# Attention in phases of four heads and 512 queries, with maxima over bank pairs and rows placed by DMA

## The chip, the cores and the metric

One core of a Trainium2 chip runs one program. The metric is device time in microseconds (us). The engines work on their own and are tied by semaphores: TensorE (PE: matmuls, with weight loads, PEld, shown apart), VectorE (DVE), ScalarE (ACT), GpSimd (POOL), and SyncE (SP), which here only issues DMAs.

## What is computed

Four pairs of an attention-like layer and an MLP-like layer on 1024 tokens of width 256. The two layers that the change touches are the first two: causal attention with 16 heads of width 16 over all 1024 tokens. The first one, cut to what matters (the second does the same with other projections):

```
qn = _layernorm(rotary(q * scale)); kn = _layernorm(rotary(k * scale))
scores = einsum('bhqd,bhkd->bhqk', qn, kn) / sqrt(hd)
scores = where(causal, scores, finfo.min)
w = softmax(scores, axis=-1)
a = einsum('bhqk,bhkd->bhqd', w, v)
out = a.transpose(0, 2, 1, 3).reshape(B, C, Dm) @ Wo + bo
```

## The kernel before

The program is a row of stages, each with a block per engine. `attention_stage` runs twice, with the tags at0 and at1. `split_stage` ahead of it writes queries and keys as three bf16 parts to DRAM, and reads them back (`read_stack`, 12 DMAs of 128 KB a group) as stacks `qs` and `ks` with 96 rows for each head, so that one matmul over 96 rows gives scores at nearly full precision. The 16 heads form 4 groups of 4 (`GH`); a group is g, a head in it j.

Softmax needs the maximum of each query over its keys. The stage finds it first, in the layout queries by keys: for each head and each tile qt of 128 queries, `max_chunk` (L581) makes the scores against up to 512 keys in one bank of PSUM, and VectorE reduces them to one number a query (`reduce_chunk`). Chunks on the diagonal are reduced by L709 together with a mask `later`, whole chunks by L712. There are 12 chunks a head. `split_max` turns the 8 maxima a query of a head into three bf16 parts (L717 to L721), `max_rows` turns these on TensorE (eight transposes of 128x3, L589), and ScalarE copies the result, 3 rows by 1024, into rows 96 to 98 of `qs` (`place_max`, L655). Rows 96 to 98 of `ks` are ones, so the second product of scores, over 99 rows, comes out with the maximum subtracted.

That second product is in the layout keys by queries. A step is 512 queries (qc) against 128 keys (kt), and has four units, one for each head. `scores` (L604) makes a unit, ScalarE takes the exponential (L669) into one of 8 buffers, GpSimd zeroes what lies above the diagonal (L697), and `values` (L621) multiplies the four units of a step by the values of four heads at once, in 4x32 columns. A group has 12 steps, 48 units.

TensorE issues in the order of the program. Group 0's maxima are made alone. After that the units of group g and the chunks of group g+1 alternate by a list (`interleave`), and the last group has no chunks beside it. PSUM holds three banks for maxima (`SB`), two for units (`TB`; five in the last group, where the three are free), one for the turned maxima and two for sums. A unit waits until ScalarE has read the unit two before it, a chunk until VectorE has read the chunk three before it. A group's first unit waits until the rows of all four heads are placed.

Of the kernel before, what the change touches and what calls it, by code (L numbers as in the profile page):

```python
# [24 lines left out]
MP = 3  # L25
# [480 lines left out]
MAX_CHUNKS = [(qt, c) for qt in range(T) for c in range(qt // 4 + 1)]  # L506

STEPS = [(qc, kt) for qc in range(NC) for kt in range((qc + 1) * CH // P)]
PER_HEAD = len(MAX_CHUNKS)
NMAX, NEXP, NST = GH * PER_HEAD, GH * len(STEPS), len(STEPS)  # L510


TURN_LAG, PLACE_LAG = 6, 2


def interleave(lead=1.05):

    chunk = [min(CH, (qt + 1) * P - c * CH) for qt, c in MAX_CHUNKS] * GH  # L520
    unit = [(qc + 1) * CH - max(qc * CH, kt * P) for qc, kt in STEPS for _ in range(GH)]
    chunks, heads, n = [[] for _ in unit], [[] for _ in unit], 0
    for u in range(NEXP):
        while n < NMAX and (u == NEXP - 1 or sum(chunk[:n + 1]) <= lead * sum(unit[:u + 1])):
            chunks[u].append(n)
            n += 1
    for j in range(GH):
        last = max(u for u in range(NEXP) if PER_HEAD * (j + 1) - 1 in chunks[u])
        heads[min(last + TURN_LAG, NEXP - 1)].append(j)
    return chunks, heads  # L530
# [6 lines left out]
def attention_stage(nc, ctx, m, tag, v_all, oT):  # L537
# [12 lines left out]
    SB, TB = 3, 2  # L550
    with ExitStack() as tmp:
# [6 lines left out]
        mx = sb("mx", [P, T, 2])  # L558
        nm = sb("nm", [P, T])
        rest = sb("rest", [P, T])  # L560
        mst = sb("mst", [P, GH, T, 4], BF16)
        later = sb("later", [P, CH])
        scores_ps = pb("scores", [P, SB + TB, CH])
        ps_s = scores_ps[:, 0:SB, :]
        ps_m = pb("ps_m", [P, N], BF16)
        ps_v = pb("ps_v", [P, 2, CH])
        block = tmp.enter_context(nc.Block())
        ROWS = STK + MP

        def unit_bank(u, last):  # L570
# [4 lines left out]
        def _(pe):
            def max_chunk(g, n, first):
                j, (qt, c) = n // len(MAX_CHUNKS), MAX_CHUNKS[n % len(MAX_CHUNKS)]
                if not (first and n < SB):
                    pe.wait_ge(s_red, g * NMAX + n - SB + 1)
                n_keys = min(CH, (qt + 1) * P - c * CH)  # L580
                pe.matmul(ps_s[:, n % SB, 0:n_keys], qs[0:STK, g, j, qt * P:qt * P + P],  # L581
                          ks[0:STK, g, j, c * CH:c * CH + n_keys], start=True, stop=True).then_inc(s_full, 1)

            def max_rows(g, j, first=False):
                pe.wait_ge(m_split, g * GH + j + 1)
                if not (first and j == 0):
                    pe.wait_ge(m_placed, g * GH + j)
                for qt in range(T):
                    ins = pe.transpose(ps_m[STK:STK + MP, qt * P:qt * P + P], mst[:, j, qt, 0:MP], m.identb[:])  # L589
                ins.then_inc(m_trans, 1)  # L590

            def scores(g, u, first, last):
                j, (qc, kt) = u % GH, STEPS[u // GH]
                if u == 0:
                    pe.wait_ge(m_placed, g * GH + GH)
                banks = TB + SB if last else TB
                if last and TB <= u < banks:
                    pe.wait_ge(s_red, (g + 1) * NMAX)
                elif not (first and u < TB):
                    behind = TB if u < TB else banks  # L600
                    pe.wait_ge(exp_done, g * NEXP + u - behind + 1)
                lo = max(qc * CH, kt * P)
                n = (qc + 1) * CH - lo
                pe.matmul(unit_bank(u, last)[:, 0:n], ks[0:ROWS, g, j, kt * P:kt * P + P], qs[0:ROWS, g, j, lo:lo + n],  # L604
                          start=True, stop=True).then_inc(st_full, 1)

            def values(g, s, first):
                qc, kt = STEPS[s]
                lo = max(qc * CH, kt * P)
                n = (qc + 1) * CH - lo  # L610
                last = kt == (qc + 1) * CH // P - 1
                if s == 0:
                    if not first:
                        pe.wait_ge(pv_evac, g * NC)
# [1528 lines left out]
```

## Time and profile before

| | |
|---|---|
| median of 3 runs | 1034.68 us (1032.92 to 1036.53) |
| the profiled execution | 1038.35 us, of which the span is 1036.6 us |
| TensorE, VectorE, ScalarE busy | 825.3, 662.0, 439.3 us |
| first attention stage, from its first matmul to its last | 92.1 to 256.9 us of the span |
| second attention stage | 398.9 to 563.0 us of the span |

A matmul's end is modelled, so the start of one and the start of the next tell more than its length. Idle time in brackets is that of the engine just ahead of an instruction, with what ended it.

### The profile page before, as it was taken

To read this page: it belongs to the slowest core of one execution; us is meant where nothing else is said; L and a number is where in the kernel's file an instruction comes from. 1 tells how busy PE (TensorE), PEld (TensorE's weight loads), DVE (VectorE), ACT (ScalarE), POOL (GpSimd) and SP (SyncE) were. 2 spreads that over 40 slices of the span, in tenths; PEclk is the share of its full clock that TensorE was granted. 3 is DMA by queue.
4 is the path that set the end of the run, shared out by engine and by line. 5 is a ranking of instruction groups with operands and counts; after the bars stand their busy time and mean duration, and the time that the engine had idled before them with its cause. 6 is when DMAs were issued, how large, how long until landed. Compare 5 with 4: busy or idle time off the path is not lost. (4 is left out here: it accounts for less than half of the span.)

```text
span 1036.6 us, 13091 instructions
## 1 busy us (share of the span) xinstructions
PE 825.3 (80%) x4290; PEld 507.2 (49%) x4290; DVE 662.0 (64%) x1738; ACT 439.3 (42%) x868; POOL 197.3 (19%) x356
## 2 busy tenths in 40 slices
PE   1525798999669976798988699666989999938797
PEld 1422223332558853233323579655556666627686
DVE  5687787780765477788862688745227774256575
ACT  4022267778332151377777453244112222224453
POOL 0533013323010022012322000010601222100053
PEclk9757599999979986599999899876999999969899
DMA  7106400000000056300000700089211111040001
GB/s 236 40 4 230 136 1 1 2 1 1 1 1 1 1 172 213 117 1 1 2 1 1 118 1 1 1 292 376 103 45 31 47 47 41 26 128 1 0 1 41
DMA packets 48568, 63.81 MB, mean 62 GB/s; under 512 B 11542, under 2 KB 33814, under 8 KB 48502
## 3 DMA queue, kind: packets, MB, share of 16 engines
q1 hardware_dynamic: 46630, 57.85, 18.1%
q0 software_dynamic: 1872, 5.13, 1.4%
q8 instruction: 35, 0.57, 0.2%
q14 instruction: 31, 0.25, 0.1%
HBM read 50.30 MB, written 15.51 MB: 63 GB/s over the span
## 5 line engine op out<-in xcount | busy, mean ns | idle before, releaser
L669 ACT ACTIVATE at1probs<-at1scores 128x512 f32<-128x512 f32 (+3 forms) x192 | 83.3, 510 | 28.4 <-PE at1scores L604 27.1
L669 ACT ACTIVATE at0probs<-at0scores 128x512 f32<-128x512 f32 (+3 forms) x192 | 83.3, 510 | 28.0 <-PE at0scores L604 26.7
L960 PE MATMUL f2ps<-gu_raw,f2xT_b 128*128 x184 | 82.9, 593 | 1.0 <-ACT f2xT_b L1035 1.0
L1053 ACT ACTIVATE f2sg<-f2ps 128x512 f32<-128x512 f32 x31 | 18.5, 597 | 137.1 <-PE f2ps L960 100.9
L581 PE MATMUL at1scores<-ks,qs 96*128 96x512 bf16 (+1 forms) x192 | 65.4, 382 | 11.3 <-DMA ks<-scratch 4.9
L581 PE MATMUL at0scores<-ks,qs 96*128 96x512 bf16 (+1 forms) x192 | 65.4, 382 | 11.3 <-DVE at0mx L709 4.6
L709 DVE CUSTOM_DVE_ANT_0 at0scores<-at0scores,at0later 128x128 f32<-128x128 f32 (+3 forms) x128 | 61.2, 505 | 11.7 <-PE at0scores L581 11.5
L709 DVE CUSTOM_DVE_ANT_0 at1scores<-at1scores,at1later 128x128 f32<-128x128 f32 (+3 forms) x128 | 61.2, 504 | 11.7 <-PE at1scores L581 11.5
L604 PE MATMUL at1scores<-qs,ks 99*128 99x512 bf16 (+3 forms) x192 | 57.6, 341 | 10.9 <-ACT at1probs L669 7.4
L604 PE MATMUL at0scores<-qs,ks 99*128 99x512 bf16 (+3 forms) x192 | 57.5, 340 | 10.9 <-ACT at0probs L669 7.4
L697 POOL TENSOR_SCALAR_AFFINE_SELECT at1probs<-at1probs 128x128 f32<-128x128 f32 x128 | 36.3, 292 | 126.6 <-ACT at1probs L669 124.5
L697 POOL TENSOR_SCALAR_AFFINE_SELECT at0probs<-at0probs 128x128 f32<-128x128 f32 x128 | 36.3, 292 | 126.2 <-ACT at0probs L669 124.1
L1129 DVE TENSOR_TENSOR f2h<-f2sg,f2ps 128x512 f32<-128x512 f32 x31 | 21.3, 686 | 60.1 <-ACT f2sg L1053 31.4
L1180 POOL DMA_INDIRECT rows_out<-xT,f2x_in x23 | 29.0, 1261 | 127.7 <-DVE xT L1117 127.7
L960 PEld LDWEIGHTS f2ps<-gu_raw,f2xT_b 128*128 128x128 f32 x184 | 34.8, 190 | 35.5 <-issue 34.4
L712 DVE TENSOR_REDUCE at1mx<-at1scores 128x1 f32<-128x512 f32 x64 | 44.1, 689 | 10.2 <-PE at1scores L581 9.9
L712 DVE TENSOR_REDUCE at0mx<-at0scores 128x1 f32<-128x512 f32 x64 | 44.1, 689 | 9.9 <-PE at0scores L581 9.5
L604 PEld LDWEIGHTS at1scores<-qs,ks 99*128 99x128 bf16 x192 | 16.9, 97 | 63.0 <-ACT at1probs L669 49.7
L604 PEld LDWEIGHTS at0scores<-qs,ks 99*128 99x128 bf16 x192 | 16.9, 97 | 62.6 <-ACT at0probs L669 50.5
L988 PE MATMUL f2ps<-dn_raw,xT 128*128 x184 | 43.7, 380 | 1.1 <-DVE xT L1117 1.1
L621 PE MATMUL at1ps_v<-at1probs,v_all 128*32 128x512 f32 (+3 forms) x384 | 43.6, 501 | 0.0
L621 PE MATMUL at0ps_v<-at0probs,v_all 128*32 128x512 f32 (+3 forms) x384 | 43.2, 497 | 0.0
(397 smaller groups left out, 1896.6 us busy)
## 6 DMA issues: line engine op xcount, KB each, us to landing
gu_raw<-in_L_ffn_w_gate_up SPq DMA_DIRECT2D x8, 1024.0 KB, 12.7
scratch<-parts SPq DMA_DIRECT2D x8, 768.0 KB, 4.1
qs<-scratch SPq DMA_DIRECT2D x48, 128.0 KB, 2.7
ks<-scratch SPq DMA_DIRECT2D x48, 128.0 KB, 2.7
dn_raw<-in_L_ffn_w_down SPq DMA_DIRECT2D x8, 512.0 KB, 12.2
f2x_in<-slots_in SPq DMA_DIRECT2D x23, 129.0 KB, 2.1
slots_in<-in_c_empty SPq DMA_DIRECT2D x1, 2944.0 KB, 17.3
traw<-in_L_ffn_w_gate_up SPq DMA_DIRECT2D x1, 2048.0 KB, 11.9
```

Source lines behind the costliest of these rows:

```text
L581: pe.matmul(ps_s[:, n % SB, 0:n_keys], qs[0:STK, g, j, qt * P:qt * P + P], ks[0:STK, g, j, c * CH:c * CH + n_keys], start=True, stop=True) ...
L604: pe.matmul(unit_bank(u, last)[:, 0:n], ks[0:ROWS, g, j, kt * P:kt * P + P], qs[0:ROWS, g, j, lo:lo + n], start=True, stop=True).then_inc( ...
L621: ins = pe.matmul(ps_v[32 * j:32 * j + 32, qc, CH - n:CH], v_all[:, g, kt, j, :], probs[:, u % NP, 0:n], start=(kt == 0), stop=last)
L669: act.activation(probs[:, u % NP, 0:n], unit_bank(u, last)[:, 0:n], ACT.Exp, scale=HD ** -0.5)\
L697: pool.affine_select(probs[:, u % NP, 0:P], probs[:, u % NP, 0:P], [[1, P]], ALU.is_ge, 0.0, base=0, channel_multiplier=-1).then_inc(maske ...
L709: dve.tensor_tensor_reduce(ps_s[:, n % SB, 0:n_keys], ps_s[:, n % SB, 0:n_keys], later[:, CH - n_keys:CH], 1.0, -3.0e38, ALU.add, ALU.max, ...
L712: dve.tensor_reduce(mx[:, qt, ch:ch + 1], ps_s[:, n % SB, 0:n_keys], AX.X, ALU.max).then_inc(s_red, 1)
L960: ins = pe.matmul(o, xT_b[:, a % 2, k, :], w, start=(k == 0), stop=(k == KD - 1))
L988: ins = pe.matmul(ps[:, 6, 0:D], hT[:, b % 2, f, :], w, start=(f == 0), stop=(f == FT - 1))
L1053: act.activation(sg[:, u % 2, :], ps[:, u % 2, :], ACT.Silu).then_inc(sgs, 1)
L1129: dve.tensor_tensor(h[:, u % 2, :], sg[:, u % 2, :], ps[:, 2 + u % 2, :], ALU.mult).then_inc(hs, 1)
L1180: pool.indirect_dma_start(ys[:, :], bass.IndirectOffsetOnAxis(ap=dest, axis=0), y[:, b % YS, :], None)\
```

## The change

Only `attention_stage` and its planning lists change. Maxima are made in phases of four heads and 512 queries (8 phases of 16 tiles). A tile's scores against all its keys, up to 1024, lie in a pair of banks, and the causal mask is added to the last 128 keys by a further matmul of two constants (`m.above`, `m.identb`). VectorE reduces a tile in one instruction. The split is done once a phase for all four heads, and so is the transpose, one of 128x48; ScalarE copies the 48 rows to SBUF and SP places them by four DMAs. There are two pair slots, used for tiles and transposes in turn. Units have three banks in every group, and sums one. The order on TensorE is one list over the whole stage: 21 tiles and the rows of phase 0 come first, and after each unit at most one more item follows while the maxima are less than 16,800 columns ahead (five after unit 15). On SP, the reads of groups 1 to 3 stand between the placements.

```diff
+PHASES = [(g, qc) for g in range(GROUPS) for qc in range(NC)]
+TILES = CH // P
+PER_PHASE = GH * TILES
+ROW_LAG, EARLY, LEAD = 2, 5, 4200
...
+    while taken < PER_PHASE + EARLY:
+        first.append(i)
...
+    for u in range(GROUPS * NEXP):
+        ahead -= queries_of(u)[1]
+        wanted = EARLY if u == PER_PHASE - 1 else ahead < LEAD * GH
+        while wanted and i < len(items):
...
+        ps_s = pb("ps_s", [P, 2, N])
+        ps_e = pb("ps_e", [P, TB, CH])
+        ps_v = pb("ps_v", [P, CH])
...
+            def max_unit(i, n):
...
+                for lo in range(0, keys, CH):
+                    hi = min(lo + CH, keys)
+                    pe.matmul(ps_s[:, i % 2, lo:hi], q, ks[0:STK, g, j, lo:hi], start=True, stop=(hi < keys))
+                pe.matmul(ps_s[:, i % 2, keys - P:keys], m.above[:], m.identb[:], start=False, stop=True)\
+                  .then_inc(s_full, 1)
+            def max_rows(i, p):
+                pe.wait_ge(m_split, p + 1)
+                free(i)
+                pe.transpose(turned, mst[:, p % 2].rearrange("p j i t -> p (j i t)"), m.identb[:]).then_inc(m_turned, 1)
...
+            def scores(u):
+                if j == 0 and kt == 0:
+                    pe.wait_ge(*rows_place(g * NC + qc))
+                if u >= TB:
+                    pe.wait_ge(exp_done, u - TB + 1)
...
+            def rows_out(p):
+                act.wait_ge(m_turned, p + 1)
+                act.activation(rows[:, p % 2, :], turned, ACT.Copy).then_inc(m_out, 1)
...
+                dve.tensor_reduce(mx[:, p % 2, j, t:t + 1], ps_s[:, i % 2, 0:keys_of(n)], AX.X, ALU.max).then_inc(s_red, 1)
...
+            def place(p):
+                g, qc = PHASES[p]
+                sp.wait_ge(m_out, p + 1)
+                for j in range(GH):
+                    src = rows[j * MP * TILES:(j + 1) * MP * TILES, p % 2, :]
+                    sp.dma_start(qs[STK:STK + MP, g, j, qc * CH:qc * CH + CH], src).then_inc(placed[p % 2], 16)
+            read_group(1)
+            place(0)
+            for n in range(2, 4):
+                sp.wait_ge(m.written[n], 16)
+            read_group(2)
+            place(1)
+            read_group(3)
+            for p in range(2, len(PHASES)):
+                place(p)
```

## Rows read from the trace of the kernel before

**Rows 1.** The page: busy time, share and count of each engine.
```profile
PE 825.3 (80%) x4290; PEld 507.2 (49%) x4290; DVE 662.0 (64%) x1738; ACT 439.3 (42%) x868; POOL 197.3 (19%) x356
```
**Rows 2.** Windows: stretch, length, busy time by engine, clock, DMA share, GB/s.
```profile
92.10:125.80 33.70, 24.20 (x81) 7.73 (x81) 27.48 (x101) 4.19 (x5) 0.81 (x2) 0.50 0.57 178
125.80:163.50 37.70, 34.11 (x225) 11.72 (x226) 29.42 (x100) 27.22 (x55) 9.10 (x32) 0.92 0.00 1
163.50:198.90 35.40, 31.79 (x225) 10.99 (x226) 28.93 (x100) 26.18 (x55) 9.11 (x32) 1.00 0.01 1
...
234.30:256.90 22.60, 21.60 (x144) 6.79 (x144) 0.00 (x0) 20.50 (x51) 8.96 (x32) 1.00 0.00 1
...
398.90:563.00 164.10, 143.91 (x896) 48.25 (x896) 114.80 (x401) 103.73 (x216) 36.85 (x130) 0.88 0.12 37
```
**Rows 3.** Timeline of the first stage's lead-in: start, length, engine, line, operation.
```profile
92.08 0.82 PE L581 MATMUL at0scores<-ks,qs 96*128 96x128 bf16 x3 [4.32 <-DMA ks<-scratch]
...
95.30 0.69 DVE L712 TENSOR_REDUCE at0mx<-at0scores 128x1 f32<-128x512 f32 x1
...
95.90 0.29 DVE L709 CUSTOM_DVE_ANT_0 at0scores<-at0scores,at0later 128x128 f32<-128x128 f32 x1
...
99.55 0.17 DVE L717 TENSOR_REDUCE at0nm<-at0mx 128x8 f32<-128x16 f32 x1
...
100.46 0.29 DVE L709 CUSTOM_DVE_ANT_0 at0scores<-at0scores,at0later 128x128 f32<-128x128 f32 x1
```
**Rows 4.** Timeline at the end of the lead-in.
```profile
125.67 1.28 ACT L669 ACT_TABLE_LOAD   x1
125.77 0.10 PEld L604 LDWEIGHTS at0scores<-qs,ks 99*128 99x128 bf16 x1 [1.46 <-DMA ks<-scratch]
```
**Rows 5.** Timeline of TensorE inside group 1.
```profile
186.14 1.06 PE L621 MATMUL at0ps_v<-at0probs,v_all 128*32 128x512 f32 x8
...
187.14 0.39 PE L604 MATMUL at0scores<-qs,ks 99*128 99x512 bf16 x1
...
187.36 0.27 PE L581 MATMUL at0scores<-ks,qs 96*128 96x256 bf16 x1
...
191.27 0.61 PE L589 MATMUL at0ps_m<-identb,at0mst 128*3 128x128 bf16 x8
...
191.81 0.34 PE L604 MATMUL at0scores<-qs,ks 99*128 99x384 bf16 x1
```
**Rows 6.** Timeline of VectorE where group 1 begins.
```profile
163.93 0.30 DVE L709 CUSTOM_DVE_ANT_0 at0scores<-at0scores,at0later 128x128 f32<-128x128 f32 x1 [2.29 <-PE at0scores L581]
```
**Rows 7.** Waits in group 1: who waited for whom, total, times, longest.
```profile
PEld at0scores L604 <- ACT at0probs L669: 13.5, 26, 1.4
ACT at0probs L669 <- PE at0scores L604: 8.2, 12, 1.5
...
PEld at0scores L581 <- DVE at0mx L709: 1.7, 5, 0.4
```
**Rows 8.** Groups by form in the first stage: busy, mean ns, idle before.
```profile
L655 ACT ACTIVATE qs<-at0ps_m 3x1024 bf16<-3x1024 bf16 x16 | 16.3, 1016 | 36.3 <-PE at0ps_m L589 36.0
...
L659 ACT ACTIVATE oT<-at0ps_v 128x512 f32<-128x512 f32 x8 | 4.9, 608 | 1.2 <-PE at0ps_v L621 1.1
```
**Rows 9.** SP's timeline (six DMA issues), and DMA issues with median time to landing.
```profile
96.30 3.76 SPq L401 DMA_DIRECT2D qs<-scratch  x6
...
qs<-scratch SPq DMA_DIRECT2D x48, 128.0 KB, 2.7
...
ident<-in_c_ident SPq DMA_DIRECT2D x1, 64.0 KB, 1.8
```
**Rows 10.** Windows around the stage's start and the clock's rise, columns as in the second group.
```profile
90.00:92.00 2.00, 0.00 (x0) 0.00 (x0) 0.00 (x0) 0.00 (x0) 0.00 (x0) 0.78 0.86 278
...
130.00:132.00 2.00, 2.00 (x7) 0.63 (x5) 1.81 (x7) 1.44 (x4) 0.85 (x4) 0.50 0.00 0
132.00:134.00 2.00, 1.85 (x13) 0.43 (x12) 1.09 (x4) 0.98 (x3) 0.44 (x3) 0.98 0.00 0
```

More of the change, by code:

```diff
@@ L502, in _ @@
             write(3)
[L506 to L530, printed above, removed]
@@ new lines, in interleave @@
+def interleave():
+    units = PER_PHASE * len(PHASES)
+    items = []
+    for n in range(units):
+        items.append(("unit", n))
+        p = (n - ROW_LAG + 1) // PER_PHASE - 1
+        if (n - ROW_LAG + 1) % PER_PHASE == 0 and p >= 0:
+            items.append(("rows", p))
+    items.append(("rows", len(PHASES) - 1))
+    ahead, i, taken = 0, 0, 0
+    first = []
+    while taken < PER_PHASE + EARLY:
+        first.append(i)
+        taken += items[i][0] == "unit"
+        ahead += keys_of(items[i][1]) if items[i][0] == "unit" else 0
+        i += 1
+    after = []
+    for u in range(GROUPS * NEXP):
+        ahead -= queries_of(u)[1]
+        now = []
+        wanted = EARLY if u == PER_PHASE - 1 else ahead < LEAD * GH
+        while wanted and i < len(items):
+            kind, n = items[i]
+            now.append(i)
+            i += 1
+            if kind == "unit":
+                ahead += keys_of(n)
+                wanted -= 1
+        after.append(now)
+    while i < len(items):
+        after[-1 - 8].append(i)
+        i += 1
+    return items, first, after
@@ L536, in attention_stage @@
+ITEMS, ITEMS_FIRST, ITEMS_AFTER = interleave()
+UNITS_UP_TO = [sum(kind == "unit" for kind, _ in ITEMS[:i + 1]) for i in range(len(ITEMS))]
+ROWS_UP_TO = [i + 1 - n for i, n in enumerate(UNITS_UP_TO)]
+ROWS_AFTER = [[ITEMS[i][1] for i in now if ITEMS[i][0] == "rows"] for now in ITEMS_AFTER]
+ROWS_FIRST = [ITEMS[i][1] for i in ITEMS_FIRST if ITEMS[i][0] == "rows"]
 @stage
@@ L557, in attention_stage @@
         probs = sb("probs", [P, NP, CH])
[L558 to L566, printed above, removed]
+        mx = sb("mx", [P, 2, GH, TILES])
+        nm, rest = (sb(n, [P, GH, TILES]) for n in ("nm", "rest"))
@@ L575, in _ @@
         def _(pe):
[L576 to L604, printed above, removed]
-                          start=True, stop=True).then_inc(st_full, 1)
@@ L607, in values, with free @@
[L607 to L614, printed above, removed]
+            def free(i):
+                if i >= 2:
+                    if ITEMS[i - 2][0] == "unit":
+                        pe.wait_ge(s_red, UNITS_UP_TO[i - 2])
+                    else:
+                        pe.wait_ge(m_out, ROWS_UP_TO[i - 2])
```

206 lines of the change are left out of this document (103 added, 103 removed).

## The prediction

> **What bounds the kernel now.** I read the page first, to see that no engine is busy all the time: TensorE 80%, VectorE 64%, ScalarE 42% [rows 1]. The chain that ended last covers only the final MLP, so it says nothing of the change, which touches the two attention stages alone. I cut the first of these at the first exponentials' scores of each group of heads, from the windows view [rows 2]: 33.7 us of lead-in, in which only maxima of group 0 are made; 37.7, 35.4 and 35.4 us for groups 0 to 2 (the third repeats the second); 22.6 us for group 3, which has no maxima beside it. That is 164.8 us; the second attention stage takes 164.1, so whatever I work out for one counts twice. The reader is to see three regimes. In the lead-in VectorE is busy 27.5 of 33.7 us while TensorE runs at a granted clock of 0.50 and ScalarE idles. In a middle group TensorE is busy 31.8 of 35.4, VectorE 28.9, ScalarE 26.2: none is free, and they wait for one another. In the last group ScalarE is busy 20.5 of 22.6.
>
> How much of TensorE's busy time is streaming must come from the starts in the timeline [rows 5], because ends are modelled: 512-column score matmuls follow each other by 0.22 us, a 512-wide block of values by 0.99 us, eight transposes of maxima by 0.54. A group has 18,432 score columns for maxima and as many for exponentials (36 units of 512 each, 7.9 us each), and nine units of values: 8.9. With four times 0.54 for transposes the floor is 26.9 of 35.4 us. At the end of a group 2.3 us pass in which VectorE stands, since the last head's maxima must be split, turned and copied before the next group starts [rows 6]. The other 6.2 us are gaps: the chain of waits of one group shows weight loads of scores waiting 13.5 us for ScalarE (much of it is streaming of values), and ScalarE waiting 8.2 us for scores [rows 7].
>
> **The change, part by part.**
> *Lead-in.* Sixteen tiles of 128 to 512 keys (5,120 columns) stand before the first placement instead of 18,432 columns. VectorE's reduction of 512 columns is followed by the next after 0.60 us [rows 3], so the floor is 6.0 us; with two slots and TensorE at half clock a small tile also pays the round trip through both engines. Bounds 6 and 12; I take 9.5, nearer the middle because the small tiles are mostly latency. The split costs 0.9 [rows 3] and stays. Then come a reduction of 640 columns that is queued ahead (0.8), one transpose and its latency (0.5, my estimate), and a ScalarE copy of 48x128, which I put at 0.3: the present copy of 3x1024 takes 1.02 [rows 8] and goes by length. SP issues four DMAs; issues cost 0.63 each [rows 9], less for few rows, so 2.4 together; 64 KB landed in 1.8 us and 128 KB in 2.7: 2.4. Sum 16.9 against 33.7: **-16.8**. The wait for group 1's reads is not new; they are issued ahead of the placement and take 12 times 0.63 = 7.6 us of SP from about 92 us, so SP is free at about 100, before the rows are ready at 104. The table load of 1.28 us before the first exponential [rows 4] hides in the DMA's time. What waits behind the placement: all of TensorE, three tiles past the transpose.
>
> *Group 0.* Its 16 short exponential units now run against 20 tiles, nearly all of 768 to 1024 keys (11,904 columns). VectorE is the limit: at 1.04 ns a column and 0.07 a reduction (from 0.60 for 512 columns and 0.69 for one with its ends) 13.8, with the split 14.8. TensorE starts at half clock; before, it rose after some 6 us of full work [rows 10], which I charge with 2 us. The next phase needs its rows at once: tiles 36 to 40 cover 2.5 us of the about 5.5 from transpose to landing, so 3 us are exposed. Then 32 exponentials with 22 tiles: TensorE 5.7 + 6.7 + 1.8 for the masks + 6.7 for values + 2.5 of gaps = 23.4. In all 43.2 against 37.7: **+5.5**.
>
> *Groups 1 and 2.* Removed: 2.2 us of transposes, and the 2.3 us at the boundary, because rows are now made a group ahead. Added: 32 mask matmuls of 128 columns. The trace shows none; bounds are the streaming alone (0.055, a quarter of 0.22) and a weight load that does not hide (0.10): 1.8 to 3.2, and I take 2.5. VectorE loses the fixed parts of 48 instructions and its separate accumulator reads: 18,432 columns at 1.04, 32 times 0.07 and two splits give 23.3 instead of 28.9 busy. ScalarE loses four copies of 1.02. The third bank lets ScalarE cover the 0.99 us of values, which two banks do barely. On the other side the ring of maxima shrinks from three single banks to two pairs, and TensorE, which issues in order, stands before a 1024-key reduction of 1.1 us. I put gaps at 4.0 (bounds 1.5 and 8). 7.9 + 7.9 + 8.9 + 2.5 + 0.1 + 4.0 = 31.3: **-4.1 each**. One bank for sums instead of two costs nothing as long as ScalarE's copy (0.6 [rows 8]) ends while two scored units still stand in banks; if that cover goes it is 0.6 twice a group.
>
> *Group 3.* The last tile falls at its start. Three banks instead of five cost little (0.4). Its second phase gets its rows 13 short units ahead, 4.2 us for a placement of 5.3: 1 us exposed. **+1.4**. In phases 3 and 5 eleven units and eleven tiles lie between, some 6.5 us, which covers it.
>
> Sum: -16.8 + 5.5 - 8.2 + 1.4 = -18.1 a stage, -36 for both. Against the profiled execution's 1038.35 that is 1002; the median of the runs is 1034.68, 3.7 lower, so I predict **998 us**.
>
> **A rule against the change.** TensorE's clock fell from 1.00 to 0.78 in the mean of the last 2 us of an idle stretch before the stage, and to 0.50 in it [rows 10]. The Trainium skill ("TensorE: Matmul & The Clock Gate", Part 1) says that throttled is the default state and that only activity releases it; the trace agrees. By it every exposed placement could send the engine back to half clock, which gives the third rival below.
>
> **Rivals.**
> *The gaps close.* With the third bank, fewer copies and a lighter VectorE, gaps fall to 1.5: groups 1 and 2 take 28.8, group 0 gains 2.5. Then -16.8 + 3.0 - 13.2 + 1.0 = -26 a stage: 983 us. For it: in the last group ScalarE already runs at 20.5 of 22.6 with values beside it. Against: the order on TensorE has two kinds of waits instead of one.
> *The middle does not gain.* The two pair slots block as much as the boundary and the copies did, and masks cost 0.10: groups 1 and 2 stay at 35.4, group 0 is 45. -16.8 + 7.3 + 0 + 2 = -7.5: 1020 us. For it: weight loads of tiles waited 1.7 us in one group for L709 with three slots [rows 7]; a 1024-key tile has one slot to hide behind.
> *Slower: the placements.* A placement of 10.5 us or more from transpose to landing is late at each of phases 1, 3, 5 and 7, by some 4 us, and an idle engine of that length falls to half clock (the 4.3 us of idle at the stage's start did it [rows 3]), which costs about 3 more after restart. Four times 7.2 is 29, less the 4 already charged: +25 against -18 gives +7 a stage, 1048 us. From a loss of 18 a stage, thus about 5.5 us for each of the four, it is slower. Against: the transfers in [rows 9] land in 1.8 to 2.7 us, and DMA is idle in the middle groups [rows 2].
> *It does not do what it says*, because the lead-in's length is really set by the reads of group 1: the maxima of group 1 start early, at unit 11, where before they began with the exponentials; DMA is busy 0.57 of the lead-in [rows 2]. If these reads end only near 112 they hold nothing before the first unit 11, so this costs at most 2 us. It is not a case of its own.
>
> **Chances.** As worked out (985 to 1012): 0.55. Gaps close (975 to 985): 0.15. Middle does not gain (1012 to 1028): 0.18. Slower: 0.08. Within 0.3%, which is what a measurement of this kernel can tell from no change: 0.04, where the second and third rival meet. The range of 8 in 10 runs from 980, which takes most of the first rival, to 1022, in the third of these. Faster 0.88, same 0.04, slower 0.08.
>
> **What the profile after would show.** First exponential's scores 16.9 us into the stage (right within 2). A second cut, at the first unit of phase 1, 20 us later, with a wait of TensorE for a DMA of about 3 us. Groups 1 and 2 at 31.3 with VectorE busy near 24 and ScalarE near 22, gaps before scores not over 4 us. The placement's landing at 1.8 to 2.7 us. Mask matmuls that follow each other or their tile by 0.055 to 0.10. The clock at 1.00 from some 23 us into the stage on. The prediction is wrong if TensorE waits for VectorE before tiles of 896 and 1024 keys for more than 4 us a group, if a placement takes over 7 us, or if the clock falls again inside the stage.

## The result, and the profile after

The changed kernel takes 1030.4 us (median of 20 runs, 1025.97 to 1035.88) beside 1034.99 for the kernel before (20 runs, 1032.92 to 1039.3): a ratio of 0.9954, 95% interval 0.9941 to 0.9968. It is faster, by 4.6 us where I had forecast 37, and the time lies outside my range. Both profiled executions can be compared as well: 1029.49 us against 1038.35, spans of 1027.7 and 1036.6. Of these 8.9 us, 5.4 are in the two attention stages (164.2 to 161.3, and 164.1 to 161.6, each from its first matmul to its last); the other 3.5 lie in stages that the change doesn't touch, and the kernel before has executions that much apart. The 164.8 us and the 22.6 of the last group that I worked with ended 0.6 us too late, behind the last copy of the sums (256.9) and not behind the last matmul (256.3).

The page of the changed kernel, busy time of each engine, and then the costliest groups of the stage that are new:

```profile
PE 824.6 (80%) x4306; PEld 515.1 (50%) x4306; DVE 630.9 (61%) x1272; ACT 413.9 (40%) x852; POOL 196.2 (19%) x352
...
L731 DVE TENSOR_REDUCE at0mx<-at0ps_s 128x1 f32<-128x128 f32 (+7 forms) x128 | 92.4, 754 | 36.7 <-PE at0ps_s L633 35.9
...
L707 ACT ACTIVATE at0probs<-at0ps_e 128x512 f32<-128x512 f32 (+3 forms) x192 | 85.0, 493 | 52.7 <-PE at0ps_e L657 51.6
```

VectorE and ScalarE did get lighter, by 31.1 and 25.4 us against [rows 1]; TensorE did not. So the work went away as planned and the time did not follow. Where it stayed shows when the first stage is cut at the first exponentials' scores of each phase. The windows view (stretch, length, busy time of PE, PEld, DVE, ACT, POOL with counts, granted clock, DMA share, GB/s): lead-in, then phases 0 to 3, 6 and 7; phases 4 and 5 repeat 2 and 3.

```profile
90.80:107.30 16.50, 11.70 (x49) 4.16 (x50) 12.00 (x26) 1.55 (x2) 0.00 (x0) 0.50 0.60 174
107.30:127.60 20.30, 17.28 (x93) 6.68 (x94) 15.92 (x25) 7.17 (x17) 4.62 (x16) 0.75 0.25 79
127.60:152.40 24.80, 23.60 (x156) 8.86 (x156) 18.81 (x27) 15.89 (x34) 3.96 (x14) 0.95 0.21 65
152.40:164.70 12.30, 10.85 (x83) 4.42 (x80) 8.07 (x20) 7.16 (x19) 5.25 (x19) 0.86 0.01 2
164.70:187.10 22.40, 21.11 (x153) 7.87 (x150) 16.89 (x24) 15.65 (x34) 4.04 (x15) 1.00 0.01 2
...
221.90:233.90 12.00, 9.29 (x57) 2.45 (x54) 2.75 (x7) 6.60 (x18) 4.73 (x19) 0.72 0.01 2
233.90:252.10 18.20, 15.61 (x108) 4.24 (x104) 0.00 (x0) 14.44 (x33) 4.75 (x18) 1.00 0.01 1
```

The same cuts, made in the traces of both kernels at the same units (phases 0, 2, 4 and 6 are short, with 16 units, the others long, with 32), first stage, in us:

| | lead-in | phase 0 | 1 | 2 | 3 | 4 | 5 | 6 | 7 | stage |
|---|---|---|---|---|---|---|---|---|---|---|
| before | 33.7 | 11.3 | 26.3 | 9.1 | 26.3 | 9.1 | 26.3 | 6.4 | 15.6 | 164.2 |
| after | 16.4 | 20.3 | 24.9 | 12.2 | 22.4 | 12.4 | 22.4 | 12.0 | 18.2 | 161.3 |
| forecast | 16.9 | 19.8 | 23.4 | 31.3 for 2 and 3 | | 31.3 for 4 and 5 | | 24.0 for 6 and 7 | | 146.7 |

The lead-in gives 17.3 us, the long phases of the middle 3.9 each, and then it is given back: 9.0 in phase 0, 3.1 to 3.3 in each short phase of the middle, 5.6 in the last short one, 2.6 in the last long one. The clock column is the surprise: 0.95, 0.86 and 0.72 in phases 1, 2 and 6, where before had 1.00. The granted clock was at its lower level, 1.2 GHz, from 123.4 to 130.2, 157.5 to 160.9, 191.6 to 195.0 and 225.8 to 232.6 us (and, as before, up to 113 us): at the end of phase 0, and in each later short phase, 2, 4 and 6. In the second stage it fell at the end of phase 0 and in phases 2 and 6, not in phase 4.

What the engine did before it fell, in the timeline of phase 2:

```profile
155.77 0.17 DVE L742 TENSOR_TENSOR at0mst<-at0rest,at0mst 128x16 bf16<-128x16 f32 x1
155.86 0.48 DVE L731 TENSOR_REDUCE at0mx<-at0ps_s 128x1 f32<-128x128 f32 x2
...
156.29 0.22 PE L640 MATMUL at0ps_s<-identb,at0mst 128*48 128x128 bf16 x1 [0.98 <-DVE at0mx L731]
...
156.54 0.27 ACT L694 ACTIVATE at0rows<-at0ps_s 48x128 bf16<-48x128 bf16 x1 [0.71 <-PE at0ps_s L640]
...
156.84 2.92 SPq L762 DMA_DIRECT2D qs<-at0rows  x4
...
157.42 1.93 PE L671 MATMUL at0ps_v<-at0probs,v_all 128*32 128x512 f32 x8
```

TensorE comes to the transpose of the rows (L640) while VectorE is still splitting them, up to L742, and the slot that it needs comes free only with the first of the small reductions queued behind the split (L731 at 155.86). It stands 0.98 us, has matmuls of 128 to 384 columns around it, and at 157.5 the clock is halved: a block of values that takes 1.06 in [rows 5] is shown with 1.93. The windows view around it, 2 us before the fall, the fall and after it:

```profile
155.50:157.40 1.90, 1.11 (x9) 0.59 (x9) 1.27 (x7) 1.19 (x4) 0.48 (x2) 1.00 0.00 0
157.50:160.90 3.40, 3.40 (x18) 1.28 (x18) 1.18 (x3) 1.43 (x5) 1.08 (x4) 0.50 0.03 8
161.00:164.70 3.70, 3.38 (x33) 1.27 (x32) 2.98 (x6) 1.66 (x6) 1.73 (x6) 1.00 0.00 0
```

Eighteen matmuls in 3.4 us at the lower level, 33 in 3.7 at the higher. Phase 4 of the second stage shows the same wait without a fall, and the phase is 1.5 us shorter than in the first (12.4); its transpose, and the window of the phase:

```profile
494.95 0.22 PE L640 MATMUL at1ps_s<-identb,at1mst 128*48 128x128 bf16 x1 [0.99 <-DVE at1mx L731]
```
```profile
491.10:502.00 10.90, 9.32 (x82) 3.96 (x78) 7.88 (x20) 6.92 (x19) 5.19 (x19) 1.00 0.01 3
```

The placements themselves behave as forecast. The timeline of the first, from transpose to the unit that needs it, and then of the first unit of phase 1:

```profile
102.40 0.27 PE L640 MATMUL at0ps_s<-identb,at0mst 128*48 128x128 bf16 x1 [1.01 <-DVE at0mx L731]
...
103.00 3.05 SPq L762 DMA_DIRECT2D qs<-at0rows  x4
...
107.26 0.59 PE L657 MATMUL at0ps_e<-qs,ks 99*128 99x512 bf16 x1 [1.55 <-DMA qs<-at0rows]
...
127.58 0.10 PEld L657 LDWEIGHTS at0ps_e<-qs,ks 99*128 99x128 bf16 x1 [0.99 <-DMA qs<-at0rows]
...
128.23 0.60 ACT L707 ACTIVATE at0probs<-at0ps_e 128x512 f32<-128x512 f32 x1 [3.92 <-PE at0ps_e L657]
```

4.86 us from the start of the transpose to the unit, and SP's four issues take 3.05 of them. At phase 1 the weight load of the first unit waits 0.99 us for its rows. ScalarE is idle for 3.92 us ahead of it, but most of that time TensorE spends on the five tiles and the values that its order puts before this unit, at the lower clock.

### The profile page after: what moved, and what is told of

Its sections match the earlier page's. It is cut to its first block and busy times, and to the rows that moved or that the text cites. A ratio compares the mean times of both kernels' runs of the same rounds, so it can differ in the third digit from the quotient of the medians.

```text
span 1027.7 us, 12729 instructions
## 1 busy us (share of the span) xinstructions
PE 824.6 (80%) x4306; PEld 515.1 (50%) x4306; DVE 630.9 (61%) x1272; ACT 413.9 (40%) x852; POOL 196.2 (19%) x352
## 5 line engine op out<-in xcount | busy, mean ns | idle before, releaser
L731 DVE TENSOR_REDUCE at0mx<-at0ps_s 128x1 f32<-128x128 f32 (+7 forms) x128 | 92.4, 754 | 36.7 <-PE at0ps_s L633 35.9
L731 DVE TENSOR_REDUCE at1mx<-at1ps_s 128x1 f32<-128x128 f32 (+7 forms) x128 | 92.3, 754 | 35.2 <-PE at1ps_s L633 34.1
L707 ACT ACTIVATE at0probs<-at0ps_e 128x512 f32<-128x512 f32 (+3 forms) x192 | 85.0, 493 | 52.7 <-PE at0ps_e L657 51.6
L707 ACT ACTIVATE at1probs<-at1ps_e 128x512 f32<-128x512 f32 (+3 forms) x192 | 84.8, 492 | 53.2 <-PE at1ps_e L657 52.1
L632 PE MATMUL at0ps_s<-ks,qs 96*128 96x512 bf16 (+3 forms) x192 | 59.6, 371 | 10.8 <-DVE at0mx L731 6.1
L632 PE MATMUL at1ps_s<-ks,qs 96*128 96x512 bf16 (+3 forms) x192 | 58.9, 368 | 11.6 <-DVE at1mx L731 6.0
L657 PE MATMUL at1ps_e<-qs,ks 99*128 99x512 bf16 (+3 forms) x192 | 58.7, 356 | 3.8 <-ACT at1probs L707 2.1
L657 PE MATMUL at0ps_e<-qs,ks 99*128 99x512 bf16 (+3 forms) x192 | 58.3, 350 | 4.0 <-ACT at0probs L707 2.1
L657 PEld LDWEIGHTS at1ps_e<-qs,ks 99*128 99x128 bf16 x192 | 17.3, 102 | 49.5 <-ACT at1probs L707 29.5
L1018 PEld LDWEIGHTS f2ps<-dn_raw,xT 128*128 128x128 f32 x184 | 33.2, 190 | 5.3 <-issue 1.7
L632 PEld LDWEIGHTS at1ps_s<-ks,qs 96*128 96x128 bf16 x192 | 17.8, 103 | 34.1 <-DVE at1mx L731 21.5
## 6 DMA issues: line engine op xcount, KB each, us to landing
dn_raw<-in_L_ffn_w_down SPq DMA_DIRECT2D x8, 512.0 KB, 12.1
```

The source lines that it names most:

```text
L632: pe.matmul(ps_s[:, i % 2, lo:hi], q, ks[0:STK, g, j, lo:hi], start=True, stop=(hi < keys))
L657: pe.matmul(ps_e[:, u % TB, 0:n], ks[0:ROWS, g, j, kt * P:kt * P + P], qs[0:ROWS, g, j, lo:lo + n], start=True, stop=True).then_inc(st_ful ...
L707: act.activation(probs[:, u % NP, 0:n], ps_e[:, u % TB, 0:n], ACT.Exp, scale=HD ** -0.5).then_inc(exp_done, 1)
L731: dve.tensor_reduce(mx[:, p % 2, j, t:t + 1], ps_s[:, i % 2, 0:keys_of(n)], AX.X, ALU.max).then_inc(s_red, 1)
L1018: ins = pe.matmul(ps[:, 6, 0:D], hT[:, b % 2, f, :], w, start=(f == 0), stop=(f == FT - 1))
```

## The experiments

Two questions stood open: what keeps groups 1 and 2 at 34.7 us instead of 31.3, and what makes group 3 30.2 instead of 24.0. All cuts below are of the first stage. The second agrees within 0.5 us except in phases where the clock fell in one stage and not, or not for as long, in the other; there they differ by up to 2.3 us. The medians of e1 and of e3 to e7 lie 0.3 to 5.5 us from the changed kernel's 1030.4, and its own executions spread over 10 us, so the argument rests on the cuts and not on these medians.

**The wait before the transpose.** `e1_lag4` puts the rows' transpose four tiles after the phase's last tile instead of two, so that the split has ended when TensorE gets there. `e3_warm` leaves the order alone and fills the waits with matmuls of 512 columns whose results nobody reads: five ahead of each transpose (shown), 14 ahead of phase 1, and 28 and one a tile in the lead-in.

```diff
-ROW_LAG, EARLY, LEAD = 2, 5, 4200
+ROW_LAG, EARLY, LEAD = 4, 5, 4200
```
```diff
+            def fill(bank, count):
+                for _ in range(count):
+                    pe.matmul(ps_e[:, bank, :], m.identb[:], m.parts[:, 0:CH], start=True, stop=True)
...
                 for i in ITEMS_AFTER[u]:
+                    if ITEMS[i][0] == "rows" and 5:
+                        pe.wait_ge(exp_done, u + 1 - TB + 1)
+                        fill((u + 1) % TB, 5)
                     item(i)
```

> The rows of a phase come four tiles behind its last tile instead of two, nothing else. In the changed kernel TensorE stands before the transpose of the rows until VectorE has split the maxima (1.0 us idle in phases 3 and 5 of the first stage, 2.0 us in phase 7). Theory A (order: this wait starves the others, and takes the clock down with it): the idle time before the rows' transpose goes in phases 1 to 6, the short phases of groups 1 and 2 fall from 12.3 to 10 us or less, and the kernel is 8 to 12 us faster than the changed one (about 1019 to 1022). Theory B (the clock falls because the short phases hold little streaming, whatever the wait): the short phases stay within 1 us of 12.3, the kernel within 3 us of the changed one. Phase 7 should not move under either, since its rows come last in the list.

> Extra matmuls of 512 columns into a free bank of scores, whose results are thrown away: 16 before the stage's first tile, one after each of the 21 first tiles, 12 before the first unit, 5 before each later transpose of rows, 14 before phase 1. Their only use is to keep TensorE at work. In the changed kernel the clock stood at 0.50 for 22 us of the first stage's lead-in and first phase, and again for 6.8, 3.4, 3.4 and 6.8 us at phases 1, 2 and 4 and 6. Theory A (the half clock took most of the missing gain): the clock stays at 1.00 from the stage's start or soon after, the first phase falls from 20.3 to 17 or 18 us, the short phases from 12.3 to 10.5, the last one from 12.0 to 9; together 8 to 11 us a stage, some 1010 us. Theory B (waits and banks, not the clock): the extra matmuls cost their time, the phases stay within 1 us, and the kernel comes out between 1028 and 1038.

Measured: e1 1030.65 us, ratio to before 0.9966 (0.9949 to 0.9983); e3 1029.62, 0.9950 (0.9935 to 0.9964). The cuts, with those that changed in bold:

| | lead-in | phase 0 | 1 | 2 | 3 | 4 | 5 | 6 | 7 | stage |
|---|---|---|---|---|---|---|---|---|---|---|
| after | 16.4 | 20.3 | 24.9 | 12.2 | 22.4 | 12.4 | 22.4 | 12.0 | 18.2 | 161.3 |
| e1_lag4 | **18.2** | 20.5 | 25.4 | **10.9** | 22.1 | **10.9** | 22.1 | 12.3 | 18.7 | 161.1 |
| e3_warm | **20.3** | 20.4 | **24.2** | **11.0** | 22.4 | **11.0** | 22.4 | **10.0** | 18.2 | 159.7 |

Windows of phase 2 in e1 and, below, in e3, and of e3 over the whole stage:

```profile
155.00:166.00 11.00, 9.48 (x83) 4.06 (x80) 7.97 (x20) 6.97 (x19) 5.25 (x19) 1.00 0.01 3
```
```profile
156.10:167.10 11.00, 10.41 (x88) 4.43 (x84) 7.93 (x20) 6.94 (x19) 5.22 (x19) 1.00 0.01 1
...
94.00:250.00 156.00, 144.91 (x989) 54.97 (x988) 98.71 (x168) 90.48 (x208) 35.99 (x127) 1.00 0.12 35
```

Either way the clock stays at 1.00, at 2.4 GHz, through phases 2 to 5, and phase 2 takes 10.9 to 11.0 instead of 12.2 us. In e3 the wait is still there, filled, and the time is the same as without it: the price of this wait is the clock, 1.3 to 1.5 us a short phase and 2.0 in the last one. The fall is not certain, though. The transposes of phases 2 and 4 waited about 1 us in the changed kernel, e4, e5 and e7, and the clock fell in 9 of these 16 phases (both stages counted); where the wait was gone (e1, e8, e12) it fell in none of 12. Nor is such a wait the only thing that comes before a fall: in e1 the clock still fell for 6.8 us at 126.6, behind a transpose that had waited 0.2 us. The wait of 2.03 us in phase 6 stays in e1, and the clock fell behind it for 10.2 us.

The clock is not most of what is missing: with it at 1.00 from 94.2 us on, the long phases of groups 1 to 3 do not move. In phases 1 to 7 it is worth 5.5 us a stage (0.7, 1.3, 1.5 and 2.0). In the lead-in and phase 0 the fillers take time themselves, so e3 can't price it there. What e1 wins in the short phases it pays in the lead-in (+1.8, the rows of phase 0 leave later), and e3's fillers cost 4 us there. Of e1's two theories, the mechanism was A's and the time of the kernel B's.

**The banks.** `e2_two_sums` gives the third unit bank back to the sums. `e4_five_banks` lets the last phase use five banks, as before, by taking the two banks of the first pair slot once the last tile is reduced.

```diff
-    NP, TB = 8, 3
+    NP, TB = 8, 2
-        ps_v = pb("ps_v", [P, CH])
+        ps_v = pb("ps_v", [P, 2, CH])
```
```diff
+        LATE = UNITS - 32
+        def unit_bank(u):
+            if u < LATE:
+                return ps_e[:, u % TB, :]
+            k = (u - LATE) % 5
+            return ps_s[:, 0, k * CH:k * CH + CH] if k < 2 else ps_e[:, (LATE - 5 + k) % TB, :]
```

> One part undone: two banks for sums and two for units' scores, as before the change. In the changed kernel values wait up to 0.9 us for ScalarE's copy of the sums, seven times a stage, and 0.33 to 0.5 us of ScalarE are idle a step in the last phase. Theory A (the single bank for sums costs more than the third bank of scores gives): 2 to 5 us faster than the changed kernel, with the waits for the copy gone. Theory B (the third bank is worth more): slower by 5 us or more, the long phases above 22.4 us, nearer the 26.3 of the kernel before.

> In the last phase alone the units also use the first pair of the maxima's banks, five in all, as before the change. The last phase of the first stage took 18.2 us with three banks where it took 15.6 with five before the change, and ScalarE stood 0.33 us idle in each step. Theory A (three banks don't cover a step's values): the last phase returns to 15.6 to 16.2 us, the kernel is 4 to 6 us faster than the changed one. Theory B (the step time comes from elsewhere, the single bank of sums or the clock): the last phase stays over 17.5, the kernel within 2 us.

Measured: e2 1047.03 us, 1.0112 (1.0074 to 1.0150); its long phases go from 22.4 to 24.4 and more, the last from 18.2 to 22.7, the stage to 170.6. So the third bank is worth 2 us in a long phase, net of what one bank of sums instead of two costs. The 4.5 us of the last phase are not the bank's alone, since the clock in it was 0.84 in e2 and 1.00 in the changed kernel. e4 1028.32 us, 0.9925 (0.9893 to 0.9956), and only the last phase moves, from 18.2 to 16.2 (16.3 in the second stage). The timelines of the last phase show how, first after, then e4 (there L668 is the scores, L682 the values):

```profile
239.95 0.10 PEld L657 LDWEIGHTS at0ps_e<-qs,ks 99*128 99x128 bf16 x1 [0.75 <-ACT at0probs L707]
...
240.28 1.06 PE L671 MATMUL at0ps_v<-at0probs,v_all 128*32 128x512 f32 x8
...
241.70 2.06 ACT L707 ACTIVATE at0probs<-at0ps_e 128x512 f32<-128x512 f32 x4 [0.33 <-PE at0ps_e L657]
...
242.68 1.06 PE L671 MATMUL at0ps_v<-at0probs,v_all 128*32 128x512 f32 x8
```
```profile
240.12 1.07 PE L682 MATMUL at0ps_v<-at0probs,v_all 128*32 128x512 f32 x8
240.55 1.09 ACT L718 ACTIVATE at0probs<-at0ps_s 128x512 f32<-128x512 f32 x2
...
242.08 1.07 PE L682 MATMUL at0ps_v<-at0probs,v_all 128*32 128x512 f32 x8
```

A step of four units takes 2.40 us with three banks (240.28 to 242.68): scores wait for a bank, then ScalarE waits for scores. With five it takes 1.96 (240.12 to 242.08), and ScalarE runs through. I had charged 0.4 us for this; it is 2.0.

**How the rows are placed.** `e5_one_dma` orders the maxima so that four transposes of 128x12 make rows that one DMA can place, instead of four DMAs.

```diff
-                for j in range(GH):
-                    src = rows[j * MP * TILES:(j + 1) * MP * TILES, p % 2, :]
-                    sp.dma_start(qs[STK:STK + MP, g, j, qc * CH:qc * CH + CH], src).then_inc(placed[p % 2], 16)
+                sp.dma_start(qs[STK:STK + MP, g, :, qc * CH:qc * CH + CH], rows[:, p % 2, :]).then_inc(placed[p % 2], 16)
```

> A phase's rows are turned by four transposes of 128x12 into 12 partitions of 512, copied by one ScalarE instruction and placed by one DMA instead of four. SP needs 0.7 us for each of the four issues now, and the first unit waits for the last one's landing. Theory A (the placement's length is exposed at phases 0 and 1): the lead-in falls from 16.4 to 14.7 us (two us of issues less, 0.3 more of ScalarE's copy), phase 0 from 20.3 to 18.6, the rest stays; 3 to 4 us a stage, 1022 to 1025. Theory B (VectorE's pace sets phase 0, so what is saved comes back as a wait further on): the lead-in falls, phase 0 and 1 together stay at 45.1, and the kernel gains 3 to 4 us at most.

Measured: 1026.65 us, 0.9916 (0.9883 to 0.9950). The timeline of its first placement:

```profile
104.19 0.59 ACT L696 ACTIVATE at0rows<-at0ps_s 12x512 bf16<-12x512 bf16 x1 [16.83 <-PE at0ps_s L641]
104.80 0.80 SPq L762 DMA_DIRECT2D qs<-at0rows  x1
...
107.18 0.59 PE L659 MATMUL at0ps_e<-qs,ks 99*128 99x512 bf16 x1 [0.31 <-DMA qs<-at0rows]
```

From the first issue to the unit it is 2.38 us instead of 4.26, and SP's issues take 0.80 of it instead of 3.05; a copy of 512 columns takes 0.32 longer than one of 128. The lead-in drops by 1.2, phase 0 by only 0.4, though the first unit of phase 1 no longer waits for its rows: the placement does not set phase 0, and this measures how little of it was exposed. The Trainium skill ("DMA: Bandwidth & Descriptors", Anatomy of one DMA) gives about 2.0 us of fixed cost for a DMA that GpSimd issues. This one is issued by SP, and its 2.38 us from issue to use lie near that figure.

**Where the tiles stand.** `e6_lead5000` lets the maxima run further ahead (`LEAD` 5000 instead of 4200), so that the last tile and its split do not fall into group 3.

> The maxima may run 20,000 columns ahead instead of 16,800, nothing else; the last tile then comes after unit 133 instead of 145, before group 3. Theory A (group 3's short phase takes 12.0 us because its end of maxima, the wait of 2.0 us for the split and the half clock behind it fall into it): this phase falls to 7 to 8 us, the wait moves into group 2's last phase, which grows by 2 to 3; 1 to 3 us a stage gained. Theory B (the short phases are bound by their own small units, masks and the single bank of sums): it stays above 10 us and the kernel doesn't move.

Measured: 1024.94 us, 0.9882 (0.9846 to 0.9919). Phase 6 goes from 12.0 to 8.5 (7.9 in the second stage), phases 2 and 4 from 12.3 to 9.1, the tiles go into phase 1, from 24.9 to 31.8. The stage gains 2.0 us (3.3 in the second): most of it only moves. What phase 6 loses in the changed kernel is in its timeline:

```profile
222.99 1.23 DVE L731 TENSOR_REDUCE at0mx<-at0ps_s 128x1 f32<-128x1024 f32 x1 [0.55 <-PE at0ps_s L633]
...
225.19 0.18 DVE L742 TENSOR_TENSOR at0mst<-at0rest,at0mst 128x16 bf16<-128x16 f32 x1
225.42 0.24 PE L640 MATMUL at0ps_s<-identb,at0mst 128*48 128x128 bf16 x1 [2.03 <-DVE at0mst L742]
...
227.37 0.60 ACT L698 ACTIVATE oT<-at0ps_v 128x512 f32<-128x512 f32 x1
...
228.03 1.94 PE L671 MATMUL at0ps_v<-at0probs,v_all 128*32 128x512 f32 x8 [0.37 <-ACT oT L698]
```

TensorE stands 2.03 us for the reduction and split of the last maxima, and the clock falls behind it. The one bank of sums shows as a wait of 0.37 us.

**The copy of the sums.** `e7_copy_early` makes ScalarE copy the sums one unit earlier.

```diff
-                if u % NEXP == GH + 1 and g > 0:
+                if u % NEXP == GH and g > 0:
...
-                if u % NEXP == (TILES + 1) * GH + 1:
+                if u % NEXP == (TILES + 1) * GH:
```

> ScalarE copies the sums out one unit earlier (behind the fifth unit of the next phase instead of the sixth). Theory A (values wait for the copy: 0.2 to 0.9 us at each of seven phase starts, and ScalarE then starves by 0.5): 0.5 us a phase, 3 us a stage, 1024 us. Theory B (the wait is covered by units in the banks): within 1.5 us of the changed kernel.

Measured: 1027.0 us, 0.9914 (0.9888 to 0.9940), but the two stages disagree: 162.6 and 155.5. Phase 3 went from 22.4 to 24.0 in the first and not in the second, phase 4 is 12.2 in the first and 10.9 in the second, and the differences lie where the clock fell or not. Phase 2 took 10.9 us in both, with the 0.98 us of wait ahead of its transpose and no fall. What the earlier copy alone is worth stays open.

**VectorE's time and the mask.** The long phases of groups 1 and 2 stay at 22.1 to 22.4 us in all of these but e2, phase 3 of e7 (24.0, with a fall of the clock in it) and phase 5 of e6 (23.5, which takes in the last tiles and their split). `e10_short_reduce` reduces only the first 128 keys of every tile, all else unchanged: its maxima are of fewer keys than the reference's. `e9_no_mask` leaves the causal mask's matmul out, so its maxima are over more keys.

```diff
-                dve.tensor_reduce(mx[:, p % 2, j, t:t + 1], ps_s[:, i % 2, 0:keys_of(n)], AX.X, ALU.max).then_inc(s_red, 1)
+                dve.tensor_reduce(mx[:, p % 2, j, t:t + 1], ps_s[:, i % 2, 0:P], AX.X, ALU.max).then_inc(s_red, 1)
```
```diff
-                pe.matmul(ps_s[:, i % 2, keys - P:keys], m.above[:], m.identb[:], start=False, stop=True)\
-                  .then_inc(s_full, 1)
+                ins.then_inc(s_full, 1)
```

> VectorE reduces only the first 128 keys of each tile, whatever its width (the maxima over the other keys are left out). VectorE falls from some 100 us of work a stage to about 40, and a slot is free again soon after its matmuls. Theory A (the two pair slots hold TensorE up): the long phases fall from 22.4 to 20.5 or less, phase 0 from 20.3 to 16 or less (what is left is the placement), the last short phase stays. Theory B (a step waits for ScalarE's turn with units, not for slots): the long phases stay within 0.5 us of 22.4; phase 0 still falls, since it is VectorE's.

> The changed kernel without the mask matmul of each tile (the maxima then take in the up to 127 keys of the tile that lie after the query; that part of the computation is left out). I had charged 2.5 us a group for 32 of them, bounds 1.8 and 3.2, and 4.0 us of gaps. Theory A (the masks are on the path of TensorE): the long phases fall from 22.4 to 21.2 or less, the short ones by 1 us, 5 us a stage or more, the kernel at 1020 or less. Theory B (TensorE's streaming doesn't set the pace of a step): long phases within 0.4 us of 22.4, the kernel within 4 us of the changed one.

| | lead-in | phase 0 | 1 | 2 | 3 | 4 | 5 | 6 | 7 | stage |
|---|---|---|---|---|---|---|---|---|---|---|
| e10 | 14.2 | 16.5 | 23.8 | 9.4 | 20.6 | 9.4 | 20.6 | 9.1 | 19.4 | 142.9 |
| e9 | 15.6 | 19.8 | 25.6 | 11.7 | 21.7 | 10.6 | 21.7 | 12.1 | 18.9 | 157.6 |

e10 takes 987.23 us, 0.9551 (0.9505 to 0.9597), and e9 1019.91, 0.9861 (0.9832 to 0.9890). The window of phase 3 in e10, and the waits of the same phase, first in the changed kernel (165 to 187 us) and then in e10: engine, line waited for, total, times, longest.

```profile
154.50:175.10 20.60, 20.60 (x152) 8.07 (x148) 6.03 (x23) 15.17 (x34) 3.97 (x14) 1.00 0.01 2
```
```profile
ACT at0probs L707 <- PE at0ps_e L657: 6.9, 11, 1.2
DVE at0mx L731 <- PE at0ps_s L633: 5.3, 8, 0.9
PEld at0ps_e L657 <- ACT at0probs L707: 5.2, 8, 0.8
PEld at0ps_s L632 <- DVE at0mx L731: 2.0, 5, 0.6
PEld at0ps_s L640 <- DVE at0mst L742: 1.1, 1, 1.1
PE at0ps_s L640 <- DVE at0mx L731: 0.8, 1, 0.8
```
```profile
DVE at0mx L731 <- PE at0ps_s L633: 14.2, 16, 1.7
ACT at0probs L707 <- PE at0ps_e L657: 5.8, 10, 1.1
PEld at0ps_e L657 <- ACT at0probs L707: 5.0, 7, 0.8
```

In the changed kernel VectorE is busy 16.9 of 22.4 us and itself waits 5.3 us for tiles, so it looks like no bound. Yet when its work falls to 6.0 us the waits of TensorE's weight loads for it (2.0, and before the transpose 1.1, which the row of PE's 0.8 shows again) leave the head of the list and the phase is 1.8 us shorter; TensorE is then shown busy for all of it. Two slots and an order that is fixed on TensorE make both wait in turn: TensorE for a slot, then VectorE for the tile that TensorE could not start. That VectorE's work costs this time is shown by e10; that it does so through the slots is my reading of the waits. With the clock held, a group goes from 33.4 (11.0 and 22.4) to 30.0 (9.4 and 20.6). Phase 0, where VectorE is busy 15.9 of 20.3 us, gains 3.8. The last long phase, which has no maxima, does not gain (19.4 against 18.2): the clock fell in it for 3.4 us, and its mean was 0.91. e9 puts the mask at 0.7 us in a long phase and, where the clock held, 10.6 against 10.9 to 11.0 in a short one: about 1.1 a group.

**Joined.** `e8_joined` has e5's placement, the transpose one tile after phase 0 and four after the others, e7's copy and e4's banks. `e11_joined_lead5000` adds `LEAD` 5000 and five banks in all of group 3 (no maxima are left beside it), `e12_joined_lead4700` the same with 4700.

```diff
-ROW_LAG, EARLY, LEAD = 2, 5, 4200
+ROW_LAG, EARLY, LEAD = (1, 4), 5, 4700
...
+        for p in range(len(PHASES) - 1):
+            if n == PER_PHASE * (p + 1) + ROW_LAG[p > 0] - 1:
+                items.append(("rows", p))
...
+        LATE = UNITS - 48
```

> Joined: one placing DMA, rows one tile behind their last tile in phase 0 and four in the others, the earlier copy, and five banks in the last phase. If the parts add up as the first four runs suggest (lead-in -2.5, short phases of groups 1 and 2 -1.4 each, last phase -2, and what the single parts here give), the stage falls from 161.3 to 150 us and the kernel to 1006 to 1010 us. If one limit stands behind all of them (TensorE's order), it stays over 1018.

> The joined kernel with the lead of 20,000 columns, so that no maxima fall into group 3, and five banks for units in all of group 3. With the lead alone the short phase of group 3 took 8.5 us (9.6 joined) but phase 1 grew by 7 us as it took more tiles, while the short phases of groups 1 and 2 fell to 9.1. If the gains add, the stage falls from 151.6 to 148 or 149 us and the kernel from 1015 to 1008 to 1010. If the tiles only move, it stays within 2 us of the joined kernel.

> The joined kernel with a lead of 18,800 columns, between the 16,800 and the 20,000 tried: the last tile comes after unit 136, so group 3 has no tiles and five banks throughout, and phase 1 takes fewer tiles than with 20,000. With 16,800 the first stage took 151.6 us, with 20,000 152.8 (phase 1 30.3 instead of 24.7, group 3 22.7 instead of 25.4, the short phases of groups 1 and 2 9.0 instead of 11.0). Theory A (a tile costs TensorE and VectorE the same wherever it stands, and only group 3's start gains): 150 to 151 us a stage, the kernel at 1008 to 1011, ratio 0.975 to 0.978. Theory B (the split at the end of the maxima costs where it falls, and moving it gains nothing): 152 to 154 us a stage, 1011 to 1015.

| | us | ratio to before | lead-in | phase 0 | 1 | 2 | 3 | 4 | 5 | 6 | 7 | stage |
|---|---|---|---|---|---|---|---|---|---|---|---|---|
| e8 | 1014.91 | 0.9804 (0.9775 to 0.9832) | 14.7 | 20.0 | 24.7 | 11.0 | 22.4 | 11.0 | 22.4 | 9.6 | 15.8 | 151.6 |
| e11 | 1011.21 | 0.9771 (0.9747 to 0.9796) | 14.7 | 19.9 | 30.3 | 9.0 | 23.2 | 9.0 | 24.1 | 6.9 | 15.8 | 152.8 |
| e12 | 1008.76 | 0.9755 (0.9731 to 0.9778) | 14.7 | 20.0 | 27.3 | 10.3 | 22.8 | 10.3 | 22.9 | 6.9 | 15.8 | 151.1 |

e8 gave less than its parts had promised (1014.91 where 1006 to 1010 was expected), and in e11 the tiles only moved (152.8 where 148 to 149 was expected, against e8's 151.6). e12 came out as expected and is the best version, 25 us faster than the kernel before (five executions, 1007.19 to 1009.55; before 1033.78 beside them). Its windows of phases 2, 3, 6 and 7:

```profile
153.60:164.00 10.40, 9.72 (x86) 4.10 (x83) 6.84 (x15) 7.22 (x18) 4.30 (x15) 1.00 0.01 3
164.00:186.80 22.80, 21.05 (x156) 7.96 (x152) 17.90 (x28) 15.65 (x34) 4.83 (x18) 1.00 0.01 2
220.00:227.00 7.00, 5.91 (x53) 1.96 (x50) 0.00 (x0) 6.34 (x19) 4.60 (x17) 1.00 0.01 3
227.00:242.70 15.70, 14.62 (x105) 4.41 (x104) 0.00 (x0) 14.04 (x33) 4.91 (x18) 1.00 0.01 2
```

The last group is back at 22.7 us, 0.7 above the 22.0 that it took before the change; the clock falls only once inside the stage, for 3.4 us at phase 1. Long phases stay at 22.8.

## Why the prediction was wrong

The direction and the gain of the lead-in were right, the rest of the sum was not. What failed is the price of the gaps between TensorE's work in the middle groups, and of group 3, where the end of the maxima stood at nothing. Term by term, for one stage:

- **"Sum 16.9 against 33.7: -16.8"** held: 16.4. So did its parts: rows 4.86 us from transpose to use where I had 5.3 to 5.5. SP's issues took 0.73 each for a few rows (2.92 for four), more than the 0.63 of a 128 KB read [rows 9], where I expected less.
- **"Group 0 ... +5.5"**: 45.2 instead of 43.2. Phase 0 was 20.3 where the terms gave 19.8, but in part by luck. VectorE's share holds (e5 and e3 nearly leave the phase, e10 takes 3.8 off), while the 3 us of exposed rows were 0.4 by e5 and 0.99 by the wait; by the timeline, most of the rest is the five tiles and the values ahead of phase 1, made at the lower clock. The 11,904 columns are right, but only 11 of the 20 tiles have 768 to 1024 keys, the other 9 have 128 to 384. Phase 1 was 24.9 instead of 23.4, of which e3 gives 0.7 to the clock.
- **"I put gaps at 4.0"** is the step that failed in groups 1 and 2. They took 34.7 instead of 31.3. By the same sum the gaps were 34.7 - 7.9 - 7.9 - 8.9 - 1.1 - 0.1 = 8.8 us, over even my upper bound of 8. The runs split them: 4.1 are there with light reductions as well (30.0 in e10, less the same 25.9), and no run says what those are made of; 3.4 come with VectorE's work (33.4 to 30.0), of which e1 gives 0.4 to the wait before the transposes; 1.3 come from the clock. In the second stage, where the clock held in phase 4, group 2 took 33.3. The mask's 2.5 was 1.1, which hides part of the error. I had named the cause myself, "TensorE, which issues in order, stands before a 1024-key reduction", and in the second rival, but had taken VectorE's 23.3 busy of 31.3 as room enough. It was busy 25.0 in group 1; a reduction of 1024 columns takes 1.22 us, not 1.1.
- **"Group 3 ... +1.4"** is the largest miss of one term: 30.2 instead of 24.0, and by the same cuts instead of 23.4, since 22.6 held 0.6 us that lie behind the last matmul. "Three banks instead of five cost little (0.4)" was 2.0 (e4). "The last tile falls at its start" I had priced at nothing beyond a late placement of 1 us: its reduction and split hold TensorE for 2.03 us, and the clock that falls behind it costs 2.0 more (e3, 12.0 to 10.0). In the second stage the clock stayed low for 13.7 us from there, and phase 7 took 19.9 instead of 18.2. With tiles earlier phase 6 is 8.5 (e6), and with five banks there too 6.9 (e11, e12).
- **The clock.** "The clock at 1.00 from some 23 us into the stage on" was wrong: it fell four times in the first stage and three times in the second. The third rival tied a fall to a placement that takes 10.5 us or more, and the two that were waited for took under 5. In the first stage each fall came 0.3 to 1.2 us behind a rows' transpose that had waited 1 to 2 us for VectorE among short matmuls, and none behind a wait for a DMA. What decides whether such a wait ends in a fall stays open (9 of 16, above). The rule that I weighed (the Trainium skill, "TensorE: Matmul & The Clock Gate", Part 1: throttled is the default and activity releases it) agrees with e3, in which added activity alone held the level; I had applied it to idle time of the placements only.

The sum of the misses: -0.5, +2.0, twice +3.4, and +6.2 is 14.5 a stage, and 161.3 - 146.7 is 14.6. Of the rivals, "the middle does not gain" was nearest, with groups 1 and 2 at 34.7 against its 35.4; but it put group 3 at +2, where it was +8.2 by the same cuts, and the 1030.4 lies above its 1028.

Open: whether deeper slots or only less VectorE time would free the 3.4 us a group (e10 changes the one and not the other; no bank is left for a third pair), what makes the clock fall behind one wait and not behind another of the same length, and what e7's copy is worth.

## What to carry to other kernels

When two engines exchange tiles through two slots and one of them issues in a fixed order that also serves a third engine, neither needs to be near full for the pair to set the time: 75% busy on VectorE still cost 1.8 us in 22.4, and cutting its work, not reading its share, shows it. Place what waits for a result (here a transpose) so many items behind the work it waits for that the wait is gone, unless its result is needed at once (in e1 the later transpose of phase 0 cost 1.8 us), and look at the granted clock by stretch, since a wait of 1 us may cost another 1.3 to 1.5 in clock. Compare stages that do the same work within one trace: where they differed, it was the clock. When a stage's last part loses its partner work, give it the banks back: a ring of three where five would do cost 2.0 of 18.2 us.

## What the runs showed of the hardware that I had not expected

- TensorE's granted clock fell to 0.50 behind a wait of only 0.98 us, in a phase of which it was busy 10.85 of 12.3 us; fillers that nobody reads (5 matmuls of 512 columns ahead of each transpose, in e3) kept it at 1.00 through 156 us. A wait of 0.99 us at the same place in phase 4 of the second stage left it at 1.00.
- SP needs at least as long to issue a placement of 3 KB (0.73 us) as a read of 128 KB (0.63 [rows 9]), so four of them are longer than what is left of the way.
- VectorE reduces 1024 columns across two banks in one instruction in 1.22 us, 128 columns in 0.29, so one for a tile costs less than two of 512 (0.69 each).
